# Four residual stages on one core: fc2's second half loaded in 32x32 blocks and turned by VectorE, three other loads moved

**Profile.** How to read it: one execution, slowest core, us unless ns; L and a number is a source line. 1 busy time by engine, 2 the same in 40 slices (tenths; PEclk the granted TensorE clock), 3 DMA queues, 4 the chain that set the end, 5 groups by cost and what they waited for, 6 DMA issues and landing times.

```text
span 227.9 us, 3356 instructions
## 1 busy us (share of the span) xinstructions
PE 222.9 (98%) x1118; PEld 186.3 (82%) x1118; DVE 144.3 (63%) x237; ACT 109.9 (48%) x180; POOL 39.5 (17%) x43
## 2 busy tenths in 40 slices
PE   8999999999999999999999999999999999999993
PEld 7898898878888898787898788788888888889993
DVE  1667789998667869987678944445544482235222
ACT  2637985695364664267485432264366352222220
POOL 2938003120003441500001000000044430000000
PEclk9999999999999999999999999999999999999999
DMA  4499874346457210462050033000500002304102
GB/s 143 121 322 135 100 106 109 71 64 99 67 84 123 43 19 14 64 83 31 8 87 1 0 45 46 5 0 0 95 0 0 0 0 43 52 0 73 22 0 92
DMA packets 73032, 13.49 MB, mean 59 GB/s; under 512 B 69023, under 2 KB 72439, under 8 KB 73015
## 3 DMA queue, kind: packets, MB, share of 16 engines
q1 hardware_dynamic: 72006, 12.21, 30.8%
q0 software_dynamic: 480, 0.53, 1.4%
q10 hardware_dynamic: 528, 0.52, 0.7%
HBM read 10.11 MB, written 2.10 MB: 54 GB/s over the span
## 4 chain that ended last, share of the span: by engine, by line
PE 95%; DMA 2%; DVE 0%; SPq 0%; issue 0%; DVEq 0%
PE hid_ps L761 13%; PE hid_ps L762 13%; PE hid_ps L763 13%; PE acc L761 12%; PE acc L762 12%; PE acc L763 11%; PE pairs L766 2%; PE pairs L878 1%; PE pairs L877 1%; PE pairs L879 1%; PE acc L983 1%; PE acc L982 1%; PE acc L981 1%; DMA idx<-in_itok_B_dram 1%; PE acc L766 1%; DMA w_raw<-in_L_cond_W_dram 1%
## 5 line engine op out<-in xcount | busy, mean ns | idle before, releaser
L1175 ACT ACTIVATE hid_hi<-hid_ps 128x512 fp32r<-128x512 f32 x32 | 19.1, 596 | 55.2 <-PE hid_ps L763 55.2
L1371 DVE SCALAR_TENSOR_TENSOR hid_lo<-hid_ps,hid_hi 128x512 fp32r<-128x512 f32 x32 | 21.9, 685 | 30.6 <-ACT hid_hi L1175 30.6
L1170 ACT ACTIVATE hid_hi<-hid_ps,bias 128x512 fp32r<-128x512 f32 x32 | 22.0, 689 | 34.3 <-PE hid_ps L763 34.1
L1189 DVE TENSOR_TENSOR hid_lo<-hid,hid_hi 128x512 fp32r<-128x512 f32 x32 | 22.2, 694 | 12.1 <-ACT hid L1173 12.0
L761 PE MATMUL acc<-hid_hi,fc_hi 128*128 128x512 f32 x64 | 25.6, 400 | 0.0
L761 PE MATMUL hid_ps<-res_hi,fc_hi 128*128 128x512 f32 x64 | 25.6, 400 | 0.0
L761 PE MATMUL hid_ps<-res_hi,wi_hi 128*128 128x512 f32 x64 | 25.4, 397 | 0.0
L762 PE MATMUL hid_ps<-res_lo,fc_hi 128*128 128x512 f32 x64 | 25.4, 396 | 0.0
L763 PE MATMUL hid_ps<-res_hi,fc_lo 128*128 128x512 f32 x64 | 25.4, 396 | 0.0
L762 PE MATMUL acc<-hid_lo,fc_hi 128*128 128x512 f32 x64 | 25.4, 396 | 0.0
L763 PE MATMUL acc<-hid_hi,fc_lo 128*128 128x512 f32 x64 | 25.3, 396 | 0.0
(11 more groups left out here) (199 smaller groups left out, 445.1 us busy)
## 6 DMA issues: line engine op xcount, KB each, us to landing
out_dram<-out_tok SPq DMA_DIRECT2D x24, 64.0 KB, 2.0
raw<-in_L_cond_fc_w_dram SPq DMA_DIRECT2D x2, 512.0 KB, 6.7
raw<-in_L_cond_wi_dram SPq DMA_DIRECT2D x16, 64.0 KB, 2.3
raw<-in_L_cond_wo_dram SPq DMA_DIRECT2D x32, 32.0 KB, 2.0
x_tok<-in_x_dram SPq DMA_DIRECT2D x16, 64.0 KB, 2.3
x_tok<-x_tok SPq DMA_DIRECT2D x32, 32.0 KB, 2.0
x_tok<-in_x_dram ACTq DMA_DIRECT2D x1, 512.0 KB, 3.4
raw<-in_L_cond_weight_dram SPq DMA_DIRECT2D x2, 256.0 KB, 3.3
```

Of the source, the lines that this page charges most:

```text
L1170: fn(dst, hid_ps[:, arg % 2], ACT.Gelu, bias=bias_fc1(j)).then_inc(hid_hi_s, 1)
L1175: fn(dst, hid_ps[:, arg % 2], ACT.Relu).then_inc(hid_hi_s, 1)
L1189: return v.tensor_tensor(lo, whole, hi.bitcast(F32), ALU.subtract)
L1371: v.scalar_tensor_tensor(out=hid_lo[:, s], in0=hid_ps[:, arg % 2], scalar=0.0, in1=hid_hi[:, s].bitcast(F32), op0=ALU.max, op1=ALU.subtrac ...
```

**Timings so far.**

- device time, median of 3 (lowest to highest): 229.84 us (229.72 to 229.87)
- the profiled execution: its time, its span: 229.56 us, 227.9 us
- TensorE busy: 222.9 us, 98% of the span
- VectorE / ScalarE / GpSimd busy: 144.3 / 109.9 / 39.5 us
- VectorE busy from 35 to 50 us: 14.84 us of 15
- TensorE's granted clock: full in all 40 slices
- waits of TensorE that the profile lists: 1.5 us, all in the prologue
- issue of fc2_1's two loads (SyncE): 12.12 us and 12.83 us
- issue of fc1_1's eight block loads (GpSimd): 16.94 to 22.17 us

**Computes.**

```
x = x + (x @ W0[subj].T + b0[subj])                       # L0
h = relu(x @ W1[lang] + b1); a = h @ W2[lang] + b2
x = x + layernorm(x + a) * gamma + beta                   # L1
h = gelu(x @ fc1_w.T + fc1_b)                             # L2, 1024 hidden
x = x + concat(h @ fc2_w.T + fc2_b, h @ experts_w[exp].T + experts_b[exp])
h = relu(x @ wi.T + 2*lora_wi(x)); y = h @ wo.T + 2*lora_wo(h)
x = x + y                                                 # L3, common + expert lora, rank 16 each
```

**Modification.** fc2_1 of batch 0 is no longer turned by TensorE: it comes by 16 block loads from SyncE instead of 2 row loads, and VectorE transposes it in place (`fc2_turn`) between `h1` and `h1_sum` of tile 1; ScalarE and VectorE then make its high and low parts from there. TensorE waits for it at the second column half of `down` 0. The 12 common lora loads of batch 0 are issued by GpSimd behind fc1_1's, wo's first half by GpSimd after the statistics of tile 1, and SyncE issues tile 2's rows ahead of wo's second half. The expert's blocks of batch 1 come in 8 loads instead of 32 (same slots, other order of the descriptors).

```diff
-    for at, piece in ((0, fc2_0), (1, fc2_1)):
-        if at == 0:
-            put(at, "x2", 0)
+    put(0, "x2", 0)
+    for at, piece in ((0, fc2_0),):
         for name in ("w_plain", "w_hi", "w_lo"):
             put(at, name, piece)
...
-    for at, name in ((1, "l1a"), (1, "h1"), (1, "h1_sum")):
-        put(at, name, 1)
+    put(1, "l1a", 1)
+    put(1, "h1", 1)
+    put(1, "fc2_turn", fc2_1)
+    put(1, "h1_sum", 1)
+    put(1, "w_hi", fc2_1)
+    put(2, "w_lo", fc2_1)
     put(2, "fc1_turn", fc1_1)
...
-            load_piece(PIECE_NO[(0, "fc2_1")])
+            parts = raw[:, SLOT[FC2_LATE]].rearrange("p (j b c) -> p j b c", j=CHUNKS, c=BLOCK)
+            sp.wait_ge(pair_full, PAIR_NO[("w_plain", (0, "w0"))] + 1)
+            for b in range(QUARTERS):
+                own = ex_w[bass.ds(expert[0], 1)].rearrange("a p h -> (a p) h")
+                rows = fc2_w[P + b * BLOCK:P + (b + 1) * BLOCK, :] if P + b * BLOCK < SHARED else own[P + b * BLOCK - SHARED:P + (b + 1) * BLOCK - SHARED, :]
+                for a in range(QUARTERS):
+                    sp.dma_start(parts[a * BLOCK:(a + 1) * BLOCK, :, b],
+                                 rows.rearrange("r (j a c) -> a r j c", a=QUARTERS, c=BLOCK)[a]).then_inc(fc2_loaded, 16)
             load_lora(0)
...
-            for piece in ("wo_0", "wi_1", "wo_1"):
-                load_piece(PIECE_NO[(0, piece)])
+            load_piece(PIECE_NO[(0, "wi_1")])
+            load_x(2)
+            load_piece(PIECE_NO[(0, "wo_1")])
...
-                            wait_plain(pe, (b, "fc2_1"))
...
+                        if j == 0 and c == 1 and layer == 2:
+                            wait_plain(pe, (b, "fc2_1"))
...
+                elif name == "fc2_turn":
+                    dve.wait_ge(fc2_loaded, 16 * QUARTERS * QUARTERS)
+                    v.transpose(raw[:, SLOT[arg]], raw[:, SLOT[arg]]).then_inc(fc2_turned, 1)
...
+                    common_lora_loads(pool, common_loaded)
...
+                    if arg == 1:
+
+                        pool.wait_ge(pair_full, PAIR_NO[("w_plain", (0, "fc2_0"))] + 1)
+                        columns = wo[:, 0:HALF].rearrange("(b r) (k a c) -> k a r b c", r=BLOCK, k=CHUNKS // 2, c=BLOCK)
+                        parts = raw[:, SLOT[(0, "wo_0")]].rearrange("p (k b c) -> p k b c", k=CHUNKS // 2, c=BLOCK)
+                        for k in range(CHUNKS // 2):
+                            for a in range(QUARTERS):
+                                pool.dma_start(parts[a * BLOCK:(a + 1) * BLOCK, k], columns[k, a]).then_inc(wo_loaded, 16)
```

More of the change, by code:

```diff
@@ L169, in make_areas @@
             free = PLAN.index((RELEASED_BY.get(name, name) if stage != ("l1a", 0) else "h1", arg))
[L170 to L175, removed]
+        area = PROLOGUE_AREA[stage] if at < FIRST_UP else min((0, 1), key=lambda a: last[a][1])
         assert area not in last or last[area][1] < at, (stage, last[area])
@@ L189 @@
 BLOCKS = [arg for name, arg in PLAN if name == "blocks_turn"]
-FC1_LATE = (0, "fc1_1")
+FC1_LATE, FC2_LATE = (0, "fc1_1"), (0, "fc2_1")
+FROM_RAW = FC1_LATE, FC2_LATE
 TURNED = [arg for name, arg in PLAN if name == "w_turn"]
@@ L317, in build @@
         blocks_loaded = [sem(f"blocks_loaded_{piece}") for _, piece in BLOCKS]
+        common_loaded, wo_loaded = sem("common_loaded"), sem("wo_loaded")
         fc1_loaded, fc1_turned = sem("fc1_loaded"), sem("fc1_turned")
+        fc2_loaded, fc2_turned = sem("fc2_loaded"), sem("fc2_turned")
         blocks_turned, blocks_diag = sem("blocks_turned"), sem("blocks_diag")
@@ L431, in build @@
         w0_blocks, ex_blocks = (raw[:, SLOT[(1, "w0")], n * K * D:(n + 1) * K * D] for n in (1, 0))
-        BLOCK_LOADS = {"w0": 16 * K * QUARTERS, "fc2_1": 16 * CHUNKS * QUARTERS}
+        BLOCK_LOADS = {"w0": 16 * K * QUARTERS, "fc2_1": 16 * QUARTERS * (D - SHARED) // BLOCK}
         def x_turned(t, k):
@@ L577, in adapt_loads, with lora_loads, common_lora_loads @@
             q.dma_start(w2_raw[A:2 * A], rows).then_inc(adapt_loaded[b], 16)
-        def lora_loads(q, b, own, a_wi, a_wo, b_wi, b_wo):
+        def lora_loads(q, done, own, a_wi, a_wo, b_wi, b_wo):
             for rep in range(3):
                 r = rep * RANK2 + own * R
-                q.dma_start(la_raw[r:r + R, 0:D], a_wi).then_inc(lora_loaded[b], 16)
-                q.dma_start(la_raw[r:r + R, D:D + F], a_wo).then_inc(lora_loaded[b], 16)
+                q.dma_start(la_raw[r:r + R, 0:D], a_wi).then_inc(done, 16)
+                q.dma_start(la_raw[r:r + R, D:D + F], a_wo).then_inc(done, 16)
                 blocks = lb_raw[rep * RANK2:(rep + 1) * RANK2].rearrange("p (n r) -> p n r", r=RANK2)[:, :, own * R:(own + 1) * R]
[L586 to L590, removed]
+                q.dma_start(blocks[:, 0:F // RANK2], b_wi.rearrange("(n p) r -> p n r", p=RANK2)).then_inc(done, 16)
+                q.dma_start(blocks[:, F // RANK2:], b_wo.rearrange("(n p) r -> p n r", p=RANK2)).then_inc(done, 16)
+        def common_lora_loads(q, done):
+            lora_loads(q, done, 0, cwi_a, cwo_a, cwi_b, cwo_b)
         block = ctx.enter_context(nc.Block())
@@ L615, in load_piece @@
                     sp.wait_ge(pair_full, PAIR_NO[("w_plain", old)] + 1)
-                if SLOT[PIECES[n]] == SLOT[FC1_LATE]:
-                    sp.wait_ge(plain_lo, BY_DVE.index(FC1_LATE) + 1)
+                for late in FROM_RAW:
+                    if SLOT[PIECES[n]] == SLOT[late] and b == 0 and n >= PIECE_NO[(0, "wi_0")]:
+                        sp.wait_ge(plain_lo, BY_DVE.index(late) + 1)
                 what, _, half = name.partition("_")
@@ L657, in load_expert_blocks @@
                 sp.wait_ge(pair_full, PAIR_NO[("w_fold", b)] + 1)
-                source = ex_w[bass.ds(expert[b], 1)].rearrange("a (b r) (k a2 c) -> k a2 r (a b) c", r=BLOCK, k=CHUNKS, c=BLOCK)
-                parts = ex_blocks.rearrange("p (k b c) -> p k b c", k=CHUNKS, c=BLOCK)
-                for k in range(CHUNKS):
+                own = ex_w[bass.ds(expert[b], 1)].rearrange("a p h -> (a p) h")
+                parts = ex_blocks.rearrange("p (j n c) -> p j n c", j=CHUNKS, c=BLOCK)
+                for n in range((D - SHARED) // BLOCK):
                     for a in range(QUARTERS):
-                        sp.dma_start(parts[a * BLOCK:(a + 1) * BLOCK, k], source[k, a]).then_inc(blocks_loaded[1], 16)
+                        rows = own[n * BLOCK:(n + 1) * BLOCK, :].rearrange("r (j a c) -> a r j c", a=QUARTERS, c=BLOCK)
+                        sp.dma_start(parts[a * BLOCK:(a + 1) * BLOCK, :, n], rows[a]).then_inc(blocks_loaded[1], 16)
             def load_lora(b):
@@ L670, in load_lora @@
                     sp.wait_ge(lb_lo, b)
-                common_lora_loads(sp, b)
+                if b:
+                    common_lora_loads(sp, lora_loaded[b])
                 for_wi, for_wo, b_wi, b_wo = (t[bass.ds(subj[b], 1)].rearrange("a r d -> (a r) d")
                                               for t in (ewi_a, ewo_a, ewi_b, ewo_b))
-                lora_loads(sp, b, 1, for_wi, for_wo, b_wi, b_wo)
+                lora_loads(sp, lora_loaded[b], 1, for_wi, for_wo, b_wi, b_wo)
             for n, (source, done) in enumerate(((subj_idx, subj_loaded), (lang_idx, lang_loaded), (exp_idx, exp_loaded))):
@@ L725, in _ @@
                     load_lora(1)
-                elif name == "ln_out" and arg + 2 < TILES:
-                    load_x(arg + 2)
+                elif stage == ("ln_out", 1):
+                    load_x(3)
                 elif stage == ("x2_tok", 3):
@@ L1062, in _ @@
                         continue
-                    if arg == FC1_LATE:
-                        act.wait_ge(fc1_turned, 1)
+                    if arg in FROM_RAW:
+                        act.wait_ge(fc1_turned if arg == FC1_LATE else fc2_turned, 1)
                         source = raw[:, SLOT[arg]]
@@ L1141, in _ @@
                 elif name == "lora_a":
-                    act.wait_ge(lora_loaded[arg], 16 * LORA_LOADS)
+                    if arg == 0:
+                        act.wait_ge(common_loaded, 16 * LORA_LOADS // 2)
+                    act.wait_ge(lora_loaded[arg], 16 * LORA_LOADS // (1 if arg else 2))
                     if arg:
@@ L1231, in _ @@
                 elif name == "w_lo" and arg in BY_DVE:
-                    source = raw[:, SLOT[arg]] if arg == FC1_LATE else pair(("w_plain", arg))
+                    source = raw[:, SLOT[arg]] if arg in FROM_RAW else pair(("w_plain", arg))
                     dve.wait_ge(plain_hi, BY_DVE.index(arg) + 1)
@@ L1341, in _ @@
                 elif name == "lora_t":
-                    dve.wait_ge(lora_loaded[arg], 16 * LORA_LOADS)
+                    if arg == 0:
+                        dve.wait_ge(common_loaded, 16 * LORA_LOADS // 2)
+                    dve.wait_ge(lora_loaded[arg], 16 * LORA_LOADS // (1 if arg else 2))
                     v.transpose(lb_raw[:], lb_raw[:]).then_inc(lb_turned, 1)
@@ L1349, in _ @@
                 elif name == "w_turn":
```

(5 more changed lines are left out.)

**Predicted.** TensorE, busy in 98% of the span, bounds the kernel; 0.79 us of transposes less 0.49 us of waiting leaves about 0.3 us at best, of which 0.2 is kept: 229.65 us, range 229.0 to 230.9.

**Outcome.** The kernel needs nearly the same time, 0.34% less.

The kernel after takes 229.33 us (median of 22 executions, 228.88 to 230.03) against 229.84 for the kernel before; the medians are 0.51 us, or 0.22%, apart. The ratio of the comparison is 0.9966, a gain of 0.34%, with a 95% interval from 0.9952 to 0.998. Executions more than 1.5% above the fastest of their kernel are left out of every ratio. The ratio is further from 1 than the medians' 0.9978; of the executions compared, the kernel before has three above 230.9 us, the kernel after none above 230.03. The profiled executions have spans of 227.6 and 227.9 us.

What follows compares the result with a forecast made beforehand.

Steps and rivals of the forecast that it cites:

- the eight transposes: On TensorE, 24.62 to 25.41 us: fc2_1's transposes leave it, worth 0.79 us; alone this would give 229.05 us.
- wait for `x2_lo`: At `up` 8, TensorE would be there at 47.18 us, find the first half done at about 47.67, and wait about 0.5.
- `x2_lo` of tile 1 comes about 0.2 us later: On VectorE: the transpose adds 1.24 us, idle times of 0.45 and 0.56 absorb about 1.0, `x2_lo` comes 0.2 later.
- The danger named, a late load: fc2_1's last load lands at 28 us, VectorE stands 1.4 us, the kernel takes about 231.0 us; slower by over 0.2%: 0.28.
- The moved loads: Common lora, wo and tile 2's rows should cost nothing, as TensorE waits for none of them before.

**Why the prediction was right, with one step missed and one term absent.**

The main cause of the faster time is that TensorE, which bounds the kernel, no longer does fc2_1's eight transposes: that is worth 0.87 us, of which two short waits for VectorE take 0.52 back and leave 0.35. Three names are needed below. `x2_lo` is VectorE's last operation on tile 1 ahead of step 8, the first step of that tile; x2_tok are four VectorE operations some microseconds ahead of it; `down` 0 is the matmul group that waits for fc2_1. "Step 0" is the first matmul of `up` 0, and "the stretch" goes from there to the last matmul.

**What TensorE gains.** The prediction priced the eight transposes at 0.79 us. Measured, the part from `up` 0 to `up` 2 became 0.87 us shorter (5.62 to 4.75 us): the matmul behind the transposes had also been followed 0.09 us late. With fc2_1 put back on TensorE and all other loads still moved, the whole stretch was 203.31 us against 203.30 before and 202.96 after, and the kernel took 229.70 us. What the traces show of the gain is therefore those transposes.

**What takes it back.** The prediction said that the first step of tile 1 would now wait for `x2_lo`, by about 0.5 us. The wait is there and costs 0.33 us, after 0.19 us were lost earlier at the second half of `down` 0, which the prediction did not name: together 0.52. With a 1.48 us VectorE operation (the low part of the lora weights, lora_a_lo) moved behind `x2_lo`, the gap at step 8 closed, the stretch fell from 202.96 to 202.65 us and the kernel took 229.14 us. With wo's first half issued by SyncE instead of GpSimd (229.27 us), `down` 0 lost nothing, TensorE arrived 0.19 us earlier at step 8 and started it at the same time, 47.56 us: one deadline, `x2_lo`, sets the gain, and the price at `down` 0 is contained in it.

**The step that missed: "`x2_lo` of tile 1 comes about 0.2 us later".** It came 0.09 us earlier, at 46.68 instead of 46.77 us. Two terms make that up. VectorE took on a 1.25 us transpose and lost some idle time, and was 0.43 us late at its sum for tile 1, ahead of x2_tok (34.62 instead of 34.19 us); that term was sized at 0.2, on the assumption that all of the 0.56 us idle time ahead of fc1_1's low part would be filled. Of it 0.45 us stayed, and the turn itself began 0.2 us late; 0.38 us of idle time ahead of that sum were filled in its place. The other term was not in the prediction at all. Before, GpSimd's 0.76 us addition of two rows ran at 40.25 us beside VectorE's x2_tok, one of whose four operations took 958 ns instead of 472. The change moved that addition to 48.91 us, and x2_tok took 1.67 instead of 2.15 us. Two of the moves did this, each enough by itself: with only the loads moved, wo's loads kept GpSimd busy and the addition ran at 48.98 us; with wo's first half back on SyncE, the row came later and it ran at 42.90. When the rows were loaded early, so that the addition met x2_tok again, one operation took 966 ns, step 8 (counted from step 0) came 0.37 us later than with wo on SyncE alone and the kernel took 229.76 us, the gain gone. With lora_a_lo moved away as well it took 228.91 us, although the addition still met x2_tok.

The Trainium skill, "SBUF — State Buffer", section "Who interferes with whom", has VectorE and GpSimd share a pair of ports as an exclusive lock; its summary adds that a VectorE operation with two SBUF inputs contends with a GpSimd operation that reads SBUF, and that the later one blocks. The traces agree: the long x2_tok operation has two SBUF inputs and started at 40.34 us, behind the addition's 40.25, while a 1.50 us transpose with one input kept its time beside the same addition at 42.90 us. In the kernel after, the addition itself took 1.88 instead of 0.76 us at 48.91 us, behind a VectorE operation of two SBUF inputs that ran from 48.71 to 50.19 us.

**Why the gain was larger than forecast.** The prediction came to 0.3 us at best and kept 0.2, so that it held a time within 0.2% of before (chance 0.46) for likelier than a faster one (0.26). Counted from step 0, `x2_lo` started 0.12 us earlier instead of 0.2 us later, which adds 0.32 us to the gain. But the first matmul of step 8 started 0.89 us after `x2_lo` did (the same in three runs: 47.57 - 46.68, 47.56 - 46.67, 48.25 - 47.36), where the prediction counted 0.70, the first half of `x2_lo` and nothing behind it; that takes 0.19. The room before the change was therefore 0.31 us and not 0.50. The second matmul of step 8 then followed after 0.31 us instead of 0.23, which takes 0.08. So 0.30 + 0.32 - 0.19 - 0.08 = 0.35 us is left, as the traces show. That the whole loss, 0.52 us, is so near the 0.49 of the prediction is luck: its errors nearly cancelled.

The medians differ by 0.51 us, the traces by 0.34, and the cause of the other 0.17 stays open. The profiled execution of the kernel before was itself a short one for that kernel, 229.56 us against its median of 229.84. And with only the loads moved, the trace shows no gain, but the median was 229.70 us against 229.96 of the kernel before in that session. Of the 63 executions of the kernel before that enter the comparisons, 18 took over 230.3 us; of the 81 executions of the seven other kernels, all of which have most of the moved loads, none did. So the moved loads, or the fewer loads for the expert's blocks, which no run takes apart, seem to do away with long executions; no trace of such an execution was taken.

**The danger named, a late load.** It was real, but just missed. Sixteen block loads took 12.4 us to issue, not 8.3: those of fc2_w started 0.65 us apart and those of the expert 0.75, where wi's, from which the price was taken, took 0.52, and one of the expert's held SyncE for 1.68 us. In the six kernels that have these loads, VectorE's transpose of them (the turn) started between 26.59 and 26.93 us and waited 0 to 0.2 us. VectorE had no room left up to `x2_lo`, so I estimate that a microsecond more in SyncE's queue would have reached the end; no run tried it.

**The moved loads.** The prediction said that they cost nothing, as TensorE waited for none of them before. That holds for the time of the kernel after, but the reason does not: TensorE waits for them by way of other engines. wo's loads on GpSimd kept the addition of the rows back, and with it ScalarE, until 50.8 us; with lora_a_lo moved, so that step 8 no longer waited, step 10 did, by 0.15 us, and by 0.31 with fc2_1's low part moved ahead as well (229.13 us).

**What to carry to other kernels.**

When an engine at 98% loses work, ask which helper's deadline now comes first, and add up that helper's path term by term: here 0.87 us gave 0.34 in the traces, and one placement of a 1.48 us operation gave 0.31 more. In that path, look at single durations, not only at counts and order: one of four equal operations that takes twice its time shows a neighbour, and moving the neighbour moves the deadline. A wait that feeds into a later wait is not a second loss.

**What the runs showed of the hardware.**

- A GpSimd addition of 64x256 float32 (0.76 to 0.80 us) doubled one 128x256 scalar_tensor_tensor of VectorE that started 0.09 to 0.12 us behind it, 958, 966 and 962 ns against medians of 472 to 475, in three kernels. It left a 96x1280 transpose at 1.50 us. Started 0.2 us inside a 1.48 us scalar_tensor_tensor of VectorE, the addition took 1.88 or 1.89 us itself, in four kernels.
- The block loads of fc2_1 move 32 KB each, eight 128-byte pieces for every partition. SyncE issued those from fc2_w 0.65 us apart and those from the chosen expert, 0.57 us each, 0.75 us apart, in the six kernels that have them; one of the expert's eight took longer in each kernel, 0.85 to 1.68 us. In the kernel before, wi's 64 KB block loads took 0.52 us each; with only the loads moved, the same loads took 0.32 to 1.12 us, 0.72 in the mean. So the price of a load is not that of its form alone.
